# A pre-softmax shift by row maxima: from two- and one-piece products of a broadcast column to four one-row products fed by small DMAs, with half of the inverse copies issued by ScalarE

## What was changed

The negated maxima are laid out as rows by DMA: for each sequence and head one DMA moves 128 partitions x 2 floats (8 bytes each) into one partition (0, 32, 64 or 96) of `max_rows`. The shift of a whole visit becomes four products, each of one row of ones with one row of 512 maxima, into four banks. They wait for the four DMAs, and stand where the second half of the first sequence's shift stood. SyncE issues the four moves per visit; of the eight inverse copies per visit it keeps four, and ScalarE issues the other four after it has taken the heads out.

```diff
+            def move_maxima(n, c):
+                for r in range(2):
+                    b = 2 * c + r
+                    sp.wait_ge(maxed, step_n(n, b) + 1)
+                    for hh in range(2):
+                        row = 32 * (2 * r + hh)
+                        sp.dma_start(max_rows[row:row + 1, c, :].bitcast(F32),
+                                     neg_max[:, b, hh * seq_tiles:(hh + 1) * seq_tiles].bitcast(F32)
+                                     ).then_inc(rows_moved[c], 16)
...
                 sp.wait_ge(*v_out_by(n, v_chunks - 1))
                 sp.wait_ge(*v_out_by(n, v_chunks - 2))
+                move_maxima(first, 0)
                 copy_half(first, 0, 1)
+                move_maxima(first, 1)
+                move_maxima(first + 1, 0)
                 spread_inverse(first, 0)
                 for i in range(1, pairs):
                     copy_half(first + i, i, 0)
+                    move_maxima(first + i, 1)
                     spread_inverse(first + i - 1, 1)
                     load_between(L, kind, i, 0)
                     copy_half(first + i, i, 1)
+                    if i + 1 < pairs:
+                        move_maxima(first + i + 1, 0)
                     spread_inverse(first + i, 0)
                     load_between(L, kind, i, 1)
...
-            def shift(n, b, rows_of_first):
...
-            def shift_whole(n, b):
...
+            def shift(n, c):
+                pe.wait_ge(rows_moved[c], (n + 1) * 64)
+                for r in range(2):
                     for hh in range(2):
+                        row = 32 * (2 * r + hh)
+                        to = score_t_of(2 * c + r, hh).rearrange("p (k s q) -> p k s q", k=seq_tiles, q=P)
+                        rows = max_rows[row:row + 1, c:c + 1, :].rearrange("a b (q s) -> a b s q", s=seq_tiles)
+                        m = nc.tensor.matmul(to, ones_r[row:row + 1, :],
+                                             rows.broadcast_to([1, seq_tiles, seq_tiles, P]),
+                                             start=False, stop=True, skip_group_check=True)
+                m.then_inc(shifted, 2)
...
+            def spread_inverse(n, c):                       # ScalarE's
+                v = visit_n(n, c)
+                act.wait_ge(inverted, v + 1)
+                act.wait_ge(heads_scaled, max(v, 1) if isinstance(v, int) else v)
+                for k in range(seq_tiles):
+                    for copy in range(2):
+                        there, here = 64 + 32 * copy, 64 + 32 * k
+                        act.dma_start(inv_wide[there:there + 32, c, k, :], inv_rows[here:here + 32, c, :]
+                                      ).then_inc(inv_spread[c], 16)
...
                 if weighed:
                     heads_out(*((n, i, 0) if c == 1 else (n - 1, i - 1, 1)))
+                    spread_inverse(*((n, 0) if c == 1 else (n - 1, 1)))
```

More of the change, by code:

```diff
@@ L101, in transformer_kernel @@
         ones = sb("ones", [P, 32])
+        ones_r = sb("ones_r", [P, P], F32R)
         neg_max = sb("neg_max", [P, batches, 2 * seq_tiles], F32R)
+        max_rows = sb("max_rows", [P, halves, seq], F32R)
         probs_t = sb("probs_t", [P, batches, 2, seq_tiles, seq])
@@ L147, in transformer_kernel @@
         shifted, exped, key_summed = sem("shifted"), sem("exped"), sem("key_summed")
-        keys_scored = sem("keys_scored")
+        rows_moved = [sem("rows_moved0"), sem("rows_moved1")]
+        ones_made = sem("ones_made")
         sum_made, pv_made, inverted = sem("sum_made"), sem("pv_made"), sem("inverted")
@@ L291, in spread_inverse @@
                 sp.wait_ge(heads_scaled, max(v, 1))
[L292 to L297, removed]
+                for k in range(seq_tiles):
+                    for copy in range(2):
+                        there, here = 32 * copy, 32 * k
+                        sp.dma_start(inv_wide[there:there + 32, c, k, :], inv_rows[here:here + 32, c, :]
+                                     ).then_inc(inv_spread[c], 16)
[8 more added lines that the diff above has]
+                                     ).then_inc(rows_moved[c], 16)
             def copy_half(n, i, c):
@@ L351, in _ @@
                                pattern=[[-1, P]], channel_multiplier=1).then_inc(ident_ready, 1)
-            pool.memset(ones[:], 1.0)
+            pool.memset(ones[:], 1.0).then_inc(ones_made, 1)
+            pool.wait_ge(ones_made, 1)
+            pool.tensor_copy(ones_r[:].rearrange("p (a b) -> p a b", b=32),
+                             ones[:, None, :].broadcast_to([P, 4, 32])).then_inc(ones_made, 1)
             pool.wait_ge(ident_ready, 1)
@@ L560, in score_keys @@
                 return m
-            def shift(n, b, rows_of_first):
[L564 to L569, removed]
-                    for hh in range(2):
[L571 to L579, removed]
@@ L619, in score_visit @@
             def score_visit(n, c, after, values=None):
-                late = values is not None and c == 1
-                if after is not None and not late:
+                opening, late = values is not None and c == 0, values is not None and c == 1
+                closing = after is None
+                if not (closing or opening or late):
                     score_rows(*after)
-                if values is None or c == 1:
+                if not opening:
                     pe.wait_ge(exped, step_n(n, 2 * c))
@@ L628, in score_visit @@
                 pe.wait_ge(qk_lo_out, proj_n(n, 2 * c + 2))
[L629 to L637, removed]
+                if opening:
+                    for j in (v_chunks - 4, v_chunks - 3):
+                        pe.wait_ge(*v_out_by(values, j))
+                score_keys(n, 2 * c)
+                if opening:
+                    for j in (v_chunks - 2, v_chunks - 1):
+                        pe.wait_ge(*v_out_by(values, j))
+                if opening or late:
+                    score_rows(*after)
+                score_keys(n, 2 * c + 1)
+                if late:
+                    shift(n, c)
                 if after is not None:
                     score_rows(after[0], after[1] + 1)
-                shift(n, 2 * c, 1)
+                if not late:
+                    shift(n, c)
             def project_visit(kind, n, c, first):
@@ L662, in visit @@
                 project_visit(kind, n, c, values is not None)
-                shift_whole(n, 2 * c + 1)
                 if values is None or c == 1:
@@ L739, in attention @@
                 score_visit(last, 0, (last, 2))
-                shift_whole(last, 1)
                 weigh_visit(last - 1, 1, "scores")
                 score_visit(last, 1, None)
-                shift_whole(last, 3)
                 weigh_visit(last, 0, "scores")
@@ L815, in _ @@
             pe.wait_ge(ident_ready, 2)
+            pe.wait_ge(ones_made, 2)
             for credit in (v_made, qk_made, wo_used, w_down_used, pv_made):
@@ L873, in heads_out @@
                                      pv_bank, ACT.Copy).then_inc(heads_out_done, 1)
+            def spread_inverse(n, c):
+                v = visit_n(n, c)
+                act.wait_ge(inverted, v + 1)
+                act.wait_ge(heads_scaled, max(v, 1) if isinstance(v, int) else v)
+                for k in range(seq_tiles):
+                    for copy in range(2):
+                        there, here = 64 + 32 * copy, 64 + 32 * k
+                        act.dma_start(inv_wide[there:there + 32, c, k, :], inv_rows[here:here + 32, c, :]
+                                      ).then_inc(inv_spread[c], 16)
             def visit(n, i, c, first, projects, weighed=True):
@@ L922, in attention @@
                     visit(last, pairs - 1, c, False, False)
+                spread_inverse(last, 1)
                 heads_out(last, pairs - 1, 1)
@@ L1174, in _ @@
             norm_first()
+            dve.wait_ge(ones_made, 2)
             dve.wait_ge(cols_loaded, 16)
```

## The program it belongs to

```python
q = (x @ Wq).reshape(b, n, HEADS, DHEAD)
k = (ctx @ Wk).reshape(b, m, HEADS, DHEAD)
v = (ctx @ Wv).reshape(b, m, HEADS, DHEAD)
sim = jnp.einsum('bihd,bjhd->bhij', q, k) * scale
attn = jax.nn.softmax(sim, axis=-1)
out = jnp.einsum('bhij,bjhd->bihd', attn, v).reshape(b, n, INNER)
return out @ Wo + bo
...
h = _ln(x, g1, be1);  x = _attn(h, h, Wq1, Wk1, Wv1, Wo1, bo1) + x
h = _ln(x, g2, be2);  x = _attn(h, context, Wq2, Wk2, Wv2, Wo2, bo2) + x
h = _ln(x, g3, be3);  y = h @ Wp + bp
a, gate = (y[..., :FF_HID], y[..., FF_HID:])
x = a * jax.nn.gelu(gate, approximate=False) @ W2 + b2 + x
```

## Where the time went without the edit

| what | value |
|---|---|
| median of 3 runs | 656.65 us (654.13 to 659.89) |
| profiled execution, its span | 660.65 us, 658.7 us |
| busy: PE, DVE, ACT, POOL | 616.6, 435.8, 294.0, 331.8 us |
| chain that ended last | PE 80%, SP's DMA issues 7% (line 296, the inverse copies, 6%), DVE 4%, ACT 2% |
| window 200 to 220 us | PE busy 20.00 us, DVE 15.54, ACT 9.85, POOL 12.20 of 20; granted clock 1.00 |
| shift products, halves (L575) | 512 of 245 ns median, 128 columns each |
| shift products, whole (L588) | 256 of 279 ns median, 256 columns each |

### Profiler output for the unedited kernel

One profiled execution on the slowest core, in us unless ns is written; L12 is line 12 of the kernel. 1 busy time (PEld: TensorE's weight loads), 2 busy tenths in 40 slices (PEclk: granted clock), 3 DMA queues, 4 the chain that ended last, 5 costly groups with the idle time before them and its releaser, 6 DMA issues.

```text
span 658.7 us, 17059 instructions
## 1 busy us (share of the span) xinstructions
PE 616.6 (94%) x6237; PEld 493.7 (75%) x6237; DVE 435.8 (66%) x654; ACT 294.0 (45%) x417; POOL 331.8 (50%) x401
## 2 busy tenths in 40 slices
PE   4989999998989999997989999999798999999897
PEld 3777777777777787776767777877686787777787
DVE  6567777733867777733757777777267777777273
ACT  2645455430645445431445455454135455454132
POOL 4236656763256656763121556666522756666320
PEclk9999999998999999998979999999999999999999
DMA  5003433330003422340001133323301132222201
GB/s 176 16 26 90 121 103 87 106 103 24 16 23 89 125 78 71 100 121 22 1 3 33 35 104 101 116 80 97 102 7 33 34 104 72 82 72 73 72 6 33
DMA packets 70873, 45.43 MB, mean 69 GB/s; under 512 B 11120, under 2 KB 67440, under 8 KB 70832
## 3 DMA queue, kind: packets, MB, share of 16 engines
q1 hardware_dynamic: 69568, 44.08, 23.6%
q0 software_dynamic: 80, 0.39, 0.2%
q10 hardware_dynamic: 1184, 0.41, 0.2%
HBM read 10.76 MB, written 0.52 MB: 17 GB/s over the span
## 4 chain that ended last, share of the span: by engine, by line
PE 80%; SPq 7%; issue 5%; DVE 4%; ACT 2%; POOL 1%; DMA 1%; POOLq 0%; DVEq 0%; ACTq 0%
PE pv L612 16%; PE score_t L557 13%; PE score L542 6%; PE pv L473 6%; PE score_t L473 6%; SPq L296 6%; PE score L673 5%; PE score_t L600 5%; PE proj L473 4%; PE score_t L588 4%; PE score_t L575 3%; PE score_t L478 3%; PE pv L478 2%; PE proj L478 2%; PE score L473 1%
## 5 line engine op out<-in xcount | busy, mean ns | idle before, releaser
L410 POOL TENSOR_TENSOR key_sum<-probs_t 128x512 f32<-128x512 f32 x128 | 164.1, 1284 | 157.3 <-ACT probs_t L866 156.6
L1054 DVE TENSOR_REDUCE neg_max<-score 128x4 fp32r<-128x1024 f32 x128 | 156.0, 1218 | 46.4 <-PE score L542 46.3
L866 ACT ACTIVATE probs_t<-score_t 128x1024 f32<-128x1024 f32 x128 | 130.0, 1022 | 120.5 <-PE score_t L575 120.5
L1062 DVE RECIPROCAL inv_rows<-score_t 128x256 f32<-128x256 f32 x64 | 112.5, 1757 | 61.6 <-PE score_t L600 61.6
L612 PE MATMUL pv<-probs_t,v_pair 128*64 128x256 f32 x1024 | 128.2, 394 | 0.2 <-DMA v_pair<-v_sb 0.2
L872 ACT ACTIVATE heads_t<-pv 128x512 f32 (+1 forms) x64 | 38.3, 598 | 152.2 <-PE pv L612 152.2
L420 POOL TENSOR_TENSOR heads_t<-heads_t,inv_wide 128x512 f32 (+1 forms) x64 | 82.2, 1284 | 43.5 <-issue 25.7
L612 PEld LDWEIGHTS pv<-probs_t,v_pair 128*64 128x64 f32 x1024 | 69.4, 140 | 42.2 <-issue 14.4
L557 PE MATMUL score_t<-q_hi,k_lo 64*128 64x256 f32 x512 | 76.6, 293 | 4.7 <-ACT probs_t L866 4.5
L673 PE MATMUL score<-wo_sb,heads_t 128*128 128x128 f32 x512 | 63.4, 282 | 11.3 <-POOL heads_t L420 11.3
L557 PE MATMUL score_t<-q_lo,k_hi 64*128 64x256 f32 x512 | 73.0, 279 | 0.0
(11 more groups left out here) (106 smaller groups left out, 948.7 us busy)
## 6 DMA issues: line engine op xcount, KB each, us to landing
v_pair<-v_sb SPq DMA_DIRECT2D x64, 256.0 KB, 2.7
inv_wide<-inv_rows SPq DMA_DIRECT2D x512, 32.0 KB, 1.8
wq_raw<-in_wq_dram SPq DMA_DIRECT2D x8, 256.0 KB, 3.2
wo_sb<-in_wo_dram SPq DMA_DIRECT2D x8, 256.0 KB, 2.9
wv_raw<-in_wv_self_dram SPq DMA_DIRECT2D x4, 256.0 KB, 4.7
wk_raw<-in_wk_self_dram SPq DMA_DIRECT2D x4, 256.0 KB, 5.0
w_up_raw<-in_w_up_dram SPq DMA_DIRECT2D x4, 256.0 KB, 3.0
wv_raw<-in_wv_cross_dram SPq DMA_DIRECT2D x4, 192.0 KB, 2.6
```

The lines of the kernel that those rows point to most:

```text
L410: pool.tensor_tensor(key_sum[:, b], p[:, :, 0, :], p[:, :, 1, :], ALU.add).then_inc(key_summed, 1)
L866: nc.scalar.activation(probs_t[:, b].rearrange("p h k q -> p (h k q)"), score_t[:, (b % 2) * 1024:(b % 2 + 1) * 1024], ACT.Exp).then_inc(e ...
L1054: nc.vector.tensor_reduce(neg_max[:, b, :], score[:].rearrange("p (u k) -> p u k", k=seq), AX.X, ALU.max, negate=True).then_inc(maxed, 1)
L1062: nc.vector.reciprocal(inv_rows[:, c, :], score_t_bank[0][:, 0:2 * P]).then_inc(inverted, 1)
```

## Measured

Change in run time: +8.3%.

The changed kernel takes 712.41 us (median of 4 runs, 710.75 to 714.92) against 658.27 us (654.13 to 661.14) for the kernel before on the same chip: ratio 1.083, 95% interval 1.076 to 1.090. That is 54 us slower; the forecast was 677 us, in a range to 699.

What follows compares the result with a forecast made beforehand. It took the loop from heads out through exponentials, K parts and weighing, delayed by ScalarE's issues, as the bound: 656.6 + 27 + 7 - 12 = 679 us; it predicted 677 us, range 650 to 699.

Steps and rivals of the forecast that it cites:

- +27: Loop visits with projections, about 52: exponentials 0.7 us late, less 0.28 us of slack, cost 0.45 to 0.6 us each.
- +7: Openings of the four attentions: waiting for four DMA issues and a landing costs about 2 us each time.
- -12: Ends of the four attentions: splitting the inverse copies over two queues gives back some 3 us each.
- which loop takes over: Heads out, exponentials, high and low K, weighing: four ScalarE issues, 2.4 us, use up 0.28 us slack and lengthen the visit.
- the shift as a pure saving: TensorE's shift per visit: four one-row products cost 0.3 to 0.9 us instead of about 1.05; the visit wins some 0.2 us.

## Review

### Why the prediction was wrong: the loop was foreseen, the openings and the last pairs were not

The time splits into four stretches per attention: the opening, up to the first copy of heads out of PSUM; the loop of 12 steps; the last pair of heads, two steps without projections; and the tail, up to the last copy of heads. The changed kernel takes 54 us more (712.4 against 658.3 us). The loop grew by 32.9 us, the openings by 21.3, the last pairs by 15.0, and the tails shrank by 15.4. The forecast had +27, +7, nothing and -12.

**The main causes.** There are two, of about the same size. The first is four DMA issues of 0.62 us each on ScalarE, between the copy of the heads and the next exponentials. They lie on the loop heads out, exponentials, high part of K, low part of K, weighing, heads out, which had only 0.28 us of slack. The kernel before with nothing changed but these four issues took 685.8 us (+27.5); its visits took 7.66 us instead of 7.01, and those of the changed kernel 7.70. So the issues make the growth of the loop. The second is the new shift, which waits for moved maxima and serves two sequences at once. With it and without ScalarE's copies (so with half of the copies left out) the kernel took 690.7 us (+32.4). It makes the growth of the openings, and with the issues that of the last pairs.

**Right: which loop takes over.** The forecast said that ScalarE's issues would start the exponentials 0.7 us late, cost 0.45 to 0.6 us per visit, and that the moved maxima had enough time inside the loop. In a visit of the loop the exponentials start 2.99 us after the heads' copy instead of 2.30, the visit is 0.55 us longer, and there is no wait for the maxima. Some luck is in it: four issues took 2.7 us and not 2.4, but they began while the copy of the heads still ran and not behind it. Every second visit lost 0.8 us, since there 0.42 us instead of 0.16 pass between the last issue and the exponentials; the mean is 0.69, and the term of 27 us became 32.9. The Trainium skill, page "DMA: Bandwidth & Descriptors", section "Issuing engines are not separate DMA queues", says that issuing from several engines saves only the time of the issue, "which is usually small relative to the DMA itself". For a single copy the trace agrees (0.62 us of issue, about 2 us to landing), but the four of a visit together, 2.7 us, are longer than one landing; what decides here is on whose path they are spent.

**Wrong: the visits of the last pair were left out.** The sum counted only visits with projections and gave nothing for the last pair of heads of each attention. They lost 15.0 us, two visits in each of four attentions. With no projections to fill it, TensorE waits there for the late exponentials, and in the changed kernel its granted clock falls after that. Its timeline:

```profile
311.41 1.94 ACT L872 ACTIVATE probs_t<-score_t 128x1024 f32<-128x1024 f32 x2 [2.79 <-PE score_t L592]
...
312.57 1.08 PE L603 MATMUL score_t<-key_sum,ones 128*32 128x128 f32 x16 [1.84 <-ACT probs_t L872]
313.58 3.11 PE L615 MATMUL pv<-probs_t,v_pair 128*64 128x256 f32 x16
```

The same 16 weighing products took 1.95 us in the kernel before and take 3.11 us here; the mean granted clock from 312 to 317 us is 0.66. The two causes show apart in the windows of one last pair each (length, busy time of PE, PEld, DVE, ACT and POOL, granted clock, DMA share, GB/s). In order: the kernel before; the copies split alone; the new shift without ScalarE's copies, at full clock and in another attention of the same trace at a fallen one; the changed kernel:

```profile
278.85:290.75 11.90, 10.86 (x145) 8.24 (x144) 6.24 (x5) 5.07 (x6) 8.46 (x8) 1.00 0.49 151
...
294.19:309.02 14.83, 10.87 (x145) 8.24 (x144) 5.96 (x4) 5.08 (x6) 8.56 (x8) 1.00 0.39 108
...
141.10:153.67 12.57, 10.20 (x129) 6.72 (x128) 6.01 (x5) 5.07 (x7) 8.55 (x8) 1.00 0.37 101
294.50:310.23 15.73, 11.71 (x129) 7.26 (x128) 6.02 (x5) 5.07 (x7) 10.00 (x9) 0.90 0.31 87
...
308.02:323.20 15.18, 11.74 (x129) 7.48 (x128) 5.97 (x4) 5.08 (x6) 8.54 (x8) 0.89 0.38 106
```

The split alone cost the four last pairs 8.8 us with the clock at 1.00 throughout, so the late exponentials alone are worth that much. The new shift without ScalarE's copies cost them 8.7 us, 7.3 of it in the two attentions where the clock fell (15.7 us against 12.6 in the other two). In the changed kernel the clock was 0.79 to 0.89 in all four.

**Wrong: the openings, 7 us forecast and 21.3 us measured.** The forecast counted issues and landing of the first moves, and nothing for what a wait does to TensorE's clock. In the second attention TensorE is busy for 1.29 of 3 us before the moved maxima arrive, and then the granted clock is 0.50 (1.2 GHz) for 13 us; the same opening of the kernel before had 1.00 throughout. Six needless products in the wait kept it at 1.00 and brought the whole kernel from 712.4 to 701.3 us. So some 10 us of the openings are the clock (up to 14 by the traces of other kernels with the moved maxima, whose openings took up to 211.7 us against 207.2 here). The other 11.6 us, at full clock and still more than the 7 forecast, go with the wait itself and the later exponentials, and are not separated.

**Half right: the ends of the attentions.** The forecast gave them -12 us because the copies of the inverse would leave by two queues; the tails measured -15.4 us. In the kernel before, TensorE's output projection stood still for the scaled heads four times, and the tails took 14.6 to 15.1 us in three attentions with a mean clock of 0.88 to 0.89, and 12.7 in the fourth with 1.00:

```profile
PE score L673 <- POOL heads_t L420: 11.3, 4, 3.3
```

(Waits in us, times, the longest.) That wait is gone in the changed kernel, and a tail takes 10.3 to 10.7 us, in which TensorE is nearly always busy. But the split of the copies is not shown to be the cause: with all eight copies back on SyncE the tails were short too (42.4 us in all). What the short tails share is when the copies begin: in the second attention SyncE began them 1.66 us behind the copy of the heads in the kernel before, 0.15 us ahead of it in the changed kernel and 1.34 us ahead of it with all eight on SyncE, whose last pairs were the slowest (80.3 us). So a part of what a tail wins may be only the other side of what the last pair ahead of it lost. Together, last pairs and tails took 104.9 us before and 104.6 in the changed kernel, so the ends as a whole won nothing. With the split alone they took 96.6.

**Wrong, but hidden: the shift as a pure saving.** The forecast said that without ScalarE's issues the visit would win 0.2 us. Without them it still took 7.32 us, 0.31 more than before, and the kernel 690.7 us. The products did become cheaper for TensorE (four in 0.64 us, against about 1.0 us for the old shift). But the exponentials of the first sequence used to wait for its own short products and now wait for one shift of both sequences, and start 0.5 us later. The loop that limits the visit pays for that, while TensorE's saving turns into idle time before the weighing. Reading the maxima in order cut a product from 695 to 497 ns: without ScalarE's copies this was worth 0.2 us a visit (679.0 us in all), with them nothing (711.8 us). Two paths run side by side from heads out to the exponentials, each longer than before, and only the longer counts. Hence the parts do not add up either: in the loop the split alone costs 31.3 us, the new shift without ScalarE's copies 14.6 us, both together 32.9 us. Not tried was a one-row shift for each sequence by itself, with its own wait, so the join of the two shifts and the new order of the scores are not told apart.

### What to carry to other kernels

A DMA issue is work for the engine that makes it: before you move issues to a computing engine, put their summed time (here four of 0.62 us) into that engine's order and follow the loop through it, with the slack that the loop has against the busiest engine. A product that gets cheaper for a saturated engine gains nothing if its result comes later on a loop that is nearly as long; look for the second loop first, and for a third behind it. When a wait is added in front of TensorE, also look at the granted clock after it: here the clock cost about as much as the wait. And count every stretch of the program: the forecast missed most where it had looked least, at the openings and the last pairs.

### What the runs showed of the hardware

- Products of one row in four row groups, into four banks, do run together: four of 695 ns each took 0.70 us in all. The Trainium skill, page "TensorE: Matmul & The Clock Gate", section "The mechanism", says that tiles in different row groups overlap with starts a few ns apart; the trace agrees.
- A product of one row with 512 columns took 695 ns when its moving row was read every second float (8 bytes) and 497 ns when read in order, with nothing else changed. The Trainium skill, page "SBUF — State Buffer", section "Door 1: The DMA port swizzle", takes a stride of up to 4 fp32 as free; for this read it was not. Why 497 ns is still more than the 390 to 400 ns of the projections' 512-column products stays open.
- The moves of the maxima (1 KB in 8-byte pieces) were hardly slower to issue and to land than the copies of 32 KB from the same queue: median 602 ns of issue and 2.1 us to landing, against 591 ns and 1.8 us.
- Six extra products of TensorE in each of four waits made the kernel 11 us faster (712.4 to 701.3); the granted clock behind the waits stayed at 1.00 instead of 0.50, and its mean rose from 0.954 to 0.980.
- ScalarE's DMA issues overlapped the instruction ahead of them: the first began 0.10 us after the start of a copy of 0.60 us.
